# Routing stage of a four-layer transformer kernel: the next quad's rows normalised ahead of this quad's places, the shared sum one quad later

## Chip, cores and metric

The kernel runs on one core of a Trainium2 chip. The metric is the device time of one execution in microseconds. Engines: TensorE (PE), VectorE (DVE), ScalarE (ACT), GpSimd (POOL), and SyncE (SP), which only issues DMAs.

## What is computed

The reference runs four layers over x of 32 batches x 128 tokens x 128 channels. Each layer is an attention and a feed-forward part. The change lies in the feed-forward part of the second layer, a mixture of 16 experts with a capacity, here cut to its core; `x` is already layer-normalised when it comes in:

```python
logits = x_tokens @ router_w + router_b
probs = softmax(logits)
vals, idx = top_k(probs, 2)
vals = vals / (sum(vals) + 1e-09)
oh_e = one_hot(idx_flat, 16)
pos = (cumsum(oh_e, axis=0) * oh_e).sum(axis=1) - 1
within = pos < C
expert_inputs = zeros((16, C, 128)).at[idx_flat, pos_c].add(x_pair * within)
expert_outputs = mlp(expert_inputs, w_gate, w_up, w_down)
out = x + mlp(x, sw_gate, sw_up, sw_down) + gathered_and_weighted
```

`mlp` is `silu(h @ wg) * (h @ wu) @ wd`. The one with the `sw_` weights is the shared expert, which every token passes. C is 640 rows for each expert.

## The kernel before

Tokens lie on the partitions. The 32 batches are worked on four at a time; four batches are a quad, and there are eight quads (0 to 7). The program is a sequence of eight stages, one after the other, each written out for each engine: attention stages L0x, L0s, L1x, L2x and L3, the first layer's experts L0m, and the second layer's two expert stages: **L1a**, the routing stage, and **L1b**, which runs the 16 experts. Within a stage each engine has its own instruction queue, in order, and the engines wait for one another through semaphores (`signal`s that count up: `at(p, g, k)` is the count after step k of quad g).

In L1a each quad g passes these steps; numbers are lines of the kernel before:

- VectorE: `ln_stats` (1023) takes mean and variance of the quad's rows into `mv`; GpSimd: `rstd_steps` (536) makes `veps` and, by a power, `rstd`. `mv` and `rstd` have one buffer.
- VectorE: `normalise_rows` (1519) writes the normalised rows to one of two row buffers (`xnp`, by the quad's parity; rows named xn or arena).
- TensorE: `norm_t` (2022) transposes them; ScalarE copies the transposes out (766); TensorE: `logits` (1969).
- VectorE: `begin_route` (1319) takes the maximum (1326) and the difference `lg` (1328); ScalarE: exponentials (931).
- VectorE: `weigh` (1344) finds the two largest, their weights, and the running counts; TensorE: `counts` (2013).
- TensorE: the shared expert's hidden products (2039, 2040); ScalarE: Silu (939); VectorE: gated products `h_s` (1539); TensorE: the down product (2049) into a PSUM bank.
- VectorE: `place` (1385) works out the rows that the tokens go to, `places` (1412), and the shares (1415, 1417).
- GpSimd: `scatter` (554) sends the normalised rows to the experts' buffer in device memory by eight indirect DMAs (561), and keeps a copy of `places` (563).
- VectorE: the shared sum `lin` = down product + normalised rows (1545), then x + lin (1550).

GpSimd's queue for quad g is: rstd of quad g+1, then the scatter of quad g. TensorE's is: hidden products of g, counts of g, transposes and logits of g+1, down product of g. VectorE's for quad g is: weigh g, gated products g, place g, normalise g+1, sum g, begin_route g+1, x+lin g, statistics g+2. On VectorE quads 1 to 4 are a loop of two quads per turn, and quads 0, 5, 6 and 7 are straight code; on GpSimd quads 1 to 6 are such a loop. L1b starts on TensorE when SyncE has loaded the first tokens, for which it waits until all scatters have landed and x of the last quad is done.

Of the kernel before, what the change touches and what calls it, by code (L numbers as in the profile page):

```python
# [21 lines left out]
ALU = mybir.AluOpType  # L22
# [4 lines left out]
U = 4  # L27
# [63 lines left out]
def program(nc, a, out):  # L91
    ctx = ExitStack()
    with ctx:
# [94 lines left out]
        h_e = [arena1[0:FC, (2 + 2 * i) * SLOTS:(4 + 2 * i) * SLOTS] for i in (0, 1)]  # L188
        gate_s = arena1[0:FC, 0:2 * 512].rearrange("p (k t) -> p k t", k=2)
        h_s = arena1[0:FC, 1024:1024 + 2 * 512].rearrange("p (k t) -> p k t", k=2)  # L190
        xnp = lambda par: (xn[:], arena3[:, 0:512].rearrange("t (u c) -> t u c", u=U))[par]
        nTp = lambda par: (nT[:], arena3[:, 512:1024].rearrange("c (u t) -> c u t", u=U))[par]
        picked = arena1[:, 1536:1536 + 16 * D].rearrange("t (i n c) -> t i n c", i=2, c=D)
        clipped = arena1[:, 3072:3072 + U * D].rearrange("t (u c) -> t u c", u=U)
# [340 lines left out]
        def _(pool):  # L535
# [18 lines left out]
            def scatter(g, par):  # L554

                p = "L1a"
                if isinstance(g, int) and g == 0:
                    pool.wait_ge(zero_filled, 16)
                wait_apart(pool, places_done.at(p, g, 1), pool_passed)
                for i in range(2 * U):  # L560
                    pool.indirect_dma_start(to_experts, bass.IndirectOffsetOnAxis(ap=places[:, par, i:i + 1], axis=0),
                                            xnp(par)[:, i // 2, :], None, bounds_check=E1 * CAP - 1, oob_is_err=False).then_inc(scattered[par], 16)
                pool.tensor_copy(places_all[:, bass.ds(g * 2 * U, 2 * U)], places[:, par, :]).then_inc(places_kept.sem, 1)

            def routed(g, par, more, behind):
# [169 lines left out]
            for p in PHASES:  # L735
# [8 lines left out]
                elif p in TILED:  # L744
                    tiled_stage(p)
                elif p == "L3":
                    masked_stage()
                elif p == "L1a":
                    rstd_steps(p, 0, 0)
                    over_parities(pool, routed)  # L750
                elif p == "L1b":
                    continue
                elif p == "L0m":
                    rstd_steps(p, 0, 0)
                    over_parities(pool, sum_experts)
                else:
                    with pool.Fori(0, QUADS) as g:
                        rstd_steps(p, g, 0)
# [263 lines left out]
        def _(dve):  # L1022
# [496 lines left out]
            def normalise_rows(g, par):  # L1519

                p = "L1a"
                dve.wait_ge(*ln.got_rstd.at(p, g, 1))
                dve.wait_ge(*tr_ps.at(p, g, 0))
                if not isinstance(g, int) or g > 1:
                    wait_apart(dve, (scattered[par], 64 * g + (0, -64)[par]), dve_passed)
                    dve.wait_ge(*lin_done.at(p, g, -1))
                wait_apart(dve, ln.got_rstd.at(p, g, 1), dve_passed)
                for u in range(U):
                    last = dve.tensor_scalar(xnp(par)[:, u, :], x[:, g * U + u, :], ln.mv[:, u, 0:1], ln.rstd[:, u:u + 1], ALU.subtract, ALU.mult)
                last.then_inc(ln.normed.sem, 1)  # L1530

            def routed(g, par, more, behind, two_more=True):

                p = "L1a"
                state = weigh(p, g, E1)
                for k in (0, 1):
                    dve.wait_ge(*h_act.at(p, g, k + 1))
                    dve.wait_ge(*y_ps.at(p, g, 0))
                    dve.tensor_tensor(h_s[:, k, :], ps[0:FC, 2 + k, :], gate_s[:, k, :], ALU.mult).then_inc(h_dve.sem, 1)
                place(g, par, *state)  # L1540
                if more:
                    normalise_rows(g + 1, 1 - par)
                dve.wait_ge(*y_ps.at(p, g, 1))
                dve.wait_ge(*quad_done.at(p, g, 0))
                dve.tensor_tensor(lin[:], quad4(ps[:, 4, :]), xnp(par), ALU.add).then_inc(lin_done.sem, 1)
                if more:
                    begin_route(p, g + 1, E1)
                xs = x[:, bass.ds(g * U, U), :]
                dve.wait_ge(*lin_done.at(p, g, 1))
                dve.tensor_tensor(xs, xs, lin[:], ALU.add).then_inc(quad_done.sem, 1)  # L1550
                if more and two_more:
                    ln_stats(p, g + 2, 0, lambda u: x[:, (g + 2) * U + u, :])

            def hidden_product(e, c):

# [68 lines left out]
            for p in PHASES:  # L1624
# [35 lines left out]
                if p == "L1a":  # L1660
# [2 lines left out]
                    normalise_rows(0, 0)  # L1663
                    begin_route(p, 0, E1)
                    ln_stats(p, 1, 0, lambda u: x[:, U + u, :])
                    routed(0, 0, True, False)
                    with dve.Fori(0, QUADS // 2 - 2) as i:
                        routed(2 * i + 1, 1, True, True)
                        routed(2 * i + 2, 0, True, True)
                    routed(QUADS - 3, 1, True, True)  # L1670
                    routed(QUADS - 2, 0, True, True, False)
                    routed(QUADS - 1, 1, False, True)
                    continue
                if p == "L1b":
                    picks = chain(*(top_keys(n, n % 2, RING_LATE) for n in range(24, B)))
# [10 lines left out]
        def _(pe):  # L1686
# [335 lines left out]
            def norm_t(g, par):  # L2022

                p = "L1a"
                pe.wait_ge(*ln.normed.at(p, g, 1))
                pe.wait_ge(*nT_done.at(p, g, 0))
                transposes(p, g, xnp(par), tr_ps)

            def routed(g, par, more, behind):

# [168 lines left out]
```

## Time and profile before

| | us |
|---|---|
| median of 3 runs | 1951.7 |
| lowest and highest run | 1947.8, 1954.19 |
| the profiled execution's own time | 1957.33 |
| its span in the profile | 1955.5 |

| engine | busy us | share of the span |
|---|---|---|
| PE (TensorE matmuls) | 1613.4 | 83% |
| PEld (TensorE weight loads, beside PE) | 1130.2 | 58% |
| DVE (VectorE) | 1281.9 | 66% |
| ACT (ScalarE) | 747.3 | 38% |
| POOL (GpSimd) | 536.0 | 27% |

The profile is of one execution. Its time stands 5.6 us over the median of the runs, and a difference taken from it is set against 1957.33 before it is moved to the median. Shares are over all eight stages; the routing stage lies near 1107 to 1280 us of the span. In rows of the order of time, the first number is the start in us from the span's start, the second the length in us; x4 after a row says that four instructions are merged; in brackets stand the engine's idle time just before and what ended it.

### The profile page before, as it was taken

To read this page: it belongs to the slowest core of one execution; us is meant where nothing else is said; L and a number is where in the kernel's file an instruction comes from. 1 tells how busy PE (TensorE), PEld (TensorE's weight loads), DVE (VectorE), ACT (ScalarE), POOL (GpSimd) and SP (SyncE) were. 2 spreads that over 40 slices of the span, in tenths; PEclk is the share of its full clock that TensorE was granted. 3 is DMA by queue.
4 is the path that set the end of the run, shared out by engine and by line. 5 is a ranking of instruction groups with operands and counts; after the bars stand their busy time and mean duration, and the time that the engine had idled before them with its cause. 6 is when DMAs were issued, how large, how long until landed. Compare 5 with 4: busy or idle time off the path is not lost. (4 is left out here: it accounts for less than half of the span.)

```text
span 1955.5 us, 59010 instructions
## 1 busy us (share of the span) xinstructions
PE 1613.4 (83%) x22633; PEld 1130.2 (58%) x22633; DVE 1281.9 (66%) x5688; ACT 747.3 (38%) x1177; POOL 536.0 (27%) x704
## 2 busy tenths in 40 slices
PE   4999959998997999878999756579638989589995
PEld 2666624554555667655666544457415666467774
DVE  2556527787877998973565555569825776658863
ACT  2444413332324666553444222224213444244441
POOL 2111022211101333332221144410245451324433
PEclk9899958998998999985999766789857999789997
DMA  7200000000000000010000000035400000000000
GB/s 205 77 3 3 3 1 8 9 9 11 13 8 17 21 21 21 21 38 1 3 3 3 2 26 26 15 102 151 119 22 25 11 14 3 2 2 8 13 13 17
DMA packets 66733, 52.17 MB, mean 27 GB/s; under 512 B 6603, under 2 KB 59243, under 8 KB 66339
## 3 DMA queue, kind: packets, MB, share of 16 engines
q1 hardware_dynamic: 61219, 41.27, 7.5%
q0 software_dynamic: 4096, 6.86, 1.2%
q8 instruction: 180, 2.95, 0.6%
q14 instruction: 86, 0.70, 0.1%
q10 hardware_dynamic: 1152, 0.39, 0.1%
HBM read 33.26 MB, written 16.78 MB: 26 GB/s over the span
## 5 line engine op out<-in xcount | busy, mean ns | idle before, releaser
L1196 DVE TENSOR_REDUCE nm<-ps 128x8 f32<-128x616 f32 (+1 forms) x256 | 230.8, 902 | 246.4 <-PE ps L1889 239.8
L882 ACT ACTIVATE pt<-ps 77x2048 f32<-77x2048 f32 (+1 forms) x128 | 239.9, 1874 | 268.4 <-PE ps L1911 268.4
L1889 PE MATMUL ps<-arena 32*128 32x308 f32 (+1 forms) x1024 | 240.2, 548 | 27.5 <-DVE nm L1196 27.3
L1489 DVE MATCH_REPLACE8 arena<-top,arena 128x77 f32<-128x77 f32 x1024 | 214.7, 223 | 0.0
L1908 PE MATMUL ps<-arena 32*77 32x128 f32 (+1 forms) x4096 | 196.0, 309 | 16.2 <-ACT mT L795 16.2
L1908 PEld LDWEIGHTS ps<-arena 32*77 32x77 f32 (+1 forms) x4096 | 141.9, 170 | 62.8 <-ACT mT L795 34.5
L1212 DVE RECIPROCAL rcd<-ps 128x128 f32<-128x128 f32 x128 | 122.2, 955 | 53.0 <-PE ps L1925 50.7
L1491 DVE MAX8 top<-arena 128x8 f32<-128x77 f32 x1024 | 156.6, 223 | 0.1
L1925 PEld LDWEIGHTS ps<-pt,arena 77*32 77x32 f32 (+1 forms) x4096 | 107.9, 113 | 73.2 <-issue 72.3
L1925 PE MATMUL ps<-pt,arena 77*32 77x128 f32 (+1 forms) x4096 | 143.9, 283 | 6.9 <-DVE arena L1216 6.9
L1925 PE MATMUL ps<-pt,onesx 77*32 77x128 f32 (+1 forms) x4096 | 142.9, 282 | 0.0
L1996 PEld LDWEIGHTS ps<-arena 128*128 128x128 f32 x1024 | 126.1, 195 | 28.1 <-issue 28.1
L1889 PEld LDWEIGHTS ps<-arena 32*128 32x128 f32 x1024 | 84.7, 202 | 88.4 <-issue 74.2
L1911 PE MATMUL ps<-mT,rsel 32*77 32x128 bf16 (+1 forms) x2048 | 126.5, 227 | 0.0
L1996 PE MATMUL ps<-arena 128*128 128x128 f32 x1024 | 126.4, 278 | 0.0
L1925 PEld LDWEIGHTS ps<-pt,onesx 77*32 77x32 f32 (+1 forms) x4096 | 120.5, 114 | 0.8
L539 POOL TENSOR_SCALAR veps<-mv 128x4 f32<-128x4 f32 x64 | 12.4, 194 | 392.2 <-DVE mv L1032 390.7
L1689 PE MATMUL ps<-ident,xn 128*128 128x128 f32 x208 | 40.2, 325 | 94.9 <-POOL xn L590 69.3
L795 ACT ACTIVATE mT<-ps 128x128 bf16<-128x128 bf16 x128 | 35.7, 279 | 215.3 <-PE ps L1897 215.3
L624 POOL COPY arena<-arena 77x128 f32<-77x128 f32 (+1 forms) x96 | 23.8, 289 | 301.1 <-PE ps L1925 173.1
L842 ACT ACTIVATE pt<-ps 77x1024 f32<-77x1024 f32 x64 | 65.2, 1018 | 81.5 <-PE ps L1787 81.5
L1689 PEld LDWEIGHTS ps<-ident,xn 128*128 128x128 f32 x208 | 26.4, 162 | 110.9 <-issue 77.2
(268 smaller groups left out, 3164.1 us busy)
## 6 DMA issues: line engine op xcount, KB each, us to landing
arena<-aw_in SPq DMA_DIRECT2D x32, 308.0 KB, 3.0
to_experts<-zrow SPq DMA_DIRECT2D x1, 5120.0 KB, 26.8
arena<-to_experts SPq DMA_DIRECT2D x16, 320.0 KB, 3.2
of_experts<-arena SPq DMA_DIRECT2D x16, 320.0 KB, 2.7
arena<-ctx_in SPq DMA_DIRECT2D x2, 1232.0 KB
x_out<-x SPq DMA_DIRECT2D x8, 256.0 KB, 2.3
arena<-w_gate_in SPq DMA_DIRECT2D x16, 88.0 KB, 2.1
arena<-w_up_in SPq DMA_DIRECT2D x16, 88.0 KB, 2.1
```

The lines of the kernel that those rows point to most:

```text
L842: act.activation(to[:, u % 2, :], ps[0:SC, bank:bank + 2, :].rearrange("k b n -> k (b n)"), ACT.Exp).then_inc(done.sem, 1)
L882: act.activation(pt2[0:keys, u % 2, :], ps[0:keys, 0:GROUPS, :].rearrange("k b n -> k (b n)"), ACT.Exp, scale=8.0 ** -0.5).then_inc(exp_do ...
L1196: dve.tensor_reduce(nm[:, u, half * 2 * PER:(half + 1) * 2 * PER].rearrange("q (b h) -> q b h", b=2), ps[:, GROUPS:GROUPS + 2, 0:PER * key ...
L1212: dve.reciprocal(rcd[:], bankB[:, S:2 * S]).then_inc(rc_done.sem, 1)
L1489: last = dve.match_replace(dst[:, i, :], top8[:, i, :], src[:, i, :], SEEN)
L1491: last = dve.max(top8[:, i, :], src[:, i, :])
L1689: last = pe.transpose(dst[:, u * 128:(u + 1) * 128], src[:, u, :], ident[:])
L1889: last = pe.matmul(ps[:, GROUPS + b, 0:PER * keys], qt[par][rows(j), u * S:(u + 1) * S], of_keys(par)[rows(j), u].rearrange("c i k -> c (i ...
L1908: pe.matmul(ps[0:keys, j, i * S:(i + 1) * S], of_keys(par)[rows(j), u, i, :], qt[par][rows(j), u * S:(u + 1) * S], start=not own, stop=False)
L1911: last = pe.matmul(ps[0:keys, j, i * S:(i + 1) * S], rsel[rows(j), i:i + 1].to_broadcast([ROWS, keys]), mT[rows(j), u % 2, :], start=False ...
L1925: last = pe.matmul(bankB[rows(j), part * S:(part + 1) * S], onesx[0:keys, i, :] if part else vx[par][0:keys, u, h, :], pt2[0:keys, u % 2, ...
L1996: last = pe.matmul(psT[1][:, e % 2, u * D:(u + 1) * D], hT[:, e % 2, k, u * S:(u + 1) * S], w2[:, 2 * e + k, :], start=k == 0, stop=k == 1)
```

## The change

On VectorE the order within a quad becomes: weigh g, sum g-1, gated products g, normalise g+1, place g, begin_route g+1, statistics g+2, x+lin g-1. After the last quad its own sum and x+lin follow. There are three row buffers in place of two, taken by the quad's number modulo 3 (the third lies in arena3 at 1024), so the normalisation of quad g waits for the scatter and the sum of quad g-3 in place of g-2. VectorE's and GpSimd's loops over quads are written out as straight code. ScalarE's instructions are the same, TensorE's too but for the row buffer that the transposes read.

```diff
--- before.py
+++ after.py
@@ -188,7 +188,7 @@
         h_e = [arena1[0:FC, (2 + 2 * i) * SLOTS:(4 + 2 * i) * SLOTS] for i in (0, 1)]
         gate_s = arena1[0:FC, 0:2 * 512].rearrange("p (k t) -> p k t", k=2)
         h_s = arena1[0:FC, 1024:1024 + 2 * 512].rearrange("p (k t) -> p k t", k=2)
-        xnp = lambda par: (xn[:], arena3[:, 0:512].rearrange("t (u c) -> t u c", u=U))[par]
+        xnp = lambda g: (xn[:], *(arena3[:, i:i + 512].rearrange("t (u c) -> t u c", u=U) for i in (0, 1024)))[g % 3]
         nTp = lambda par: (nT[:], arena3[:, 512:1024].rearrange("c (u t) -> c u t", u=U))[par]
         picked = arena1[:, 1536:1536 + 16 * D].rearrange("t (i n c) -> t i n c", i=2, c=D)
         clipped = arena1[:, 3072:3072 + U * D].rearrange("t (u c) -> t u c", u=U)
@@ -559,7 +559,7 @@
                 wait_apart(pool, places_done.at(p, g, 1), pool_passed)
                 for i in range(2 * U):
                     pool.indirect_dma_start(to_experts, bass.IndirectOffsetOnAxis(ap=places[:, par, i:i + 1], axis=0),
-                                            xnp(par)[:, i // 2, :], None, bounds_check=E1 * CAP - 1, oob_is_err=False).then_inc(scattered[par], 16)
+                                            xnp(g)[:, i // 2, :], None, bounds_check=E1 * CAP - 1, oob_is_err=False).then_inc(scattered[par], 16)
                 pool.tensor_copy(places_all[:, bass.ds(g * 2 * U, 2 * U)], places[:, par, :]).then_inc(places_kept.sem, 1)
 
             def routed(g, par, more, behind):
@@ -747,7 +747,7 @@
                     masked_stage()
                 elif p == "L1a":
                     rstd_steps(p, 0, 0)
-                    over_parities(pool, routed)
+                    written_out(routed)
                 elif p == "L1b":
                     continue
                 elif p == "L0m":
@@ -1521,35 +1521,47 @@
                 p = "L1a"
                 dve.wait_ge(*ln.got_rstd.at(p, g, 1))
                 dve.wait_ge(*tr_ps.at(p, g, 0))
-                if not isinstance(g, int) or g > 1:
-                    wait_apart(dve, (scattered[par], 64 * g + (0, -64)[par]), dve_passed)
-                    dve.wait_ge(*lin_done.at(p, g, -1))
+                if g > 2:
+                    wait_apart(dve, (scattered[(g - 3) % 2], 128 * ((g - 3) // 2 + 1)), dve_passed)
+                    dve.wait_ge(*lin_done.at(p, g, -2))
                 wait_apart(dve, ln.got_rstd.at(p, g, 1), dve_passed)
                 for u in range(U):
-                    last = dve.tensor_scalar(xnp(par)[:, u, :], x[:, g * U + u, :], ln.mv[:, u, 0:1], ln.rstd[:, u:u + 1], ALU.subtract, ALU.mult)
+                    last = dve.tensor_scalar(xnp(g)[:, u, :], x[:, g * U + u, :], ln.mv[:, u, 0:1], ln.rstd[:, u:u + 1], ALU.subtract, ALU.mult)
                 last.then_inc(ln.normed.sem, 1)
 
-            def routed(g, par, more, behind, two_more=True):
+            def shared_sum(g):
 
                 p = "L1a"
+                dve.wait_ge(*y_ps.at(p, g, 1))
+                dve.wait_ge(*quad_done.at(p, g, 0))
+                dve.tensor_tensor(lin[:], quad4(ps[:, 4, :]), xnp(g), ALU.add).then_inc(lin_done.sem, 1)
+
+            def shared_added(g):
+
+                p = "L1a"
+                xs = x[:, g * U:(g + 1) * U, :]
+                dve.wait_ge(*lin_done.at(p, g, 1))
+                dve.tensor_tensor(xs, xs, lin[:], ALU.add).then_inc(quad_done.sem, 1)
+
+            def routed(g):
+
+                p, par = "L1a", g % 2
                 state = weigh(p, g, E1)
+                if g:
+                    shared_sum(g - 1)
                 for k in (0, 1):
                     dve.wait_ge(*h_act.at(p, g, k + 1))
                     dve.wait_ge(*y_ps.at(p, g, 0))
                     dve.tensor_tensor(h_s[:, k, :], ps[0:FC, 2 + k, :], gate_s[:, k, :], ALU.mult).then_inc(h_dve.sem, 1)
+                if g + 1 < QUADS:
+                    normalise_rows(g + 1, 1 - par)
                 place(g, par, *state)
-                if more:
-                    normalise_rows(g + 1, 1 - par)
-                dve.wait_ge(*y_ps.at(p, g, 1))
-                dve.wait_ge(*quad_done.at(p, g, 0))
-                dve.tensor_tensor(lin[:], quad4(ps[:, 4, :]), xnp(par), ALU.add).then_inc(lin_done.sem, 1)
-                if more:
+                if g + 1 < QUADS:
                     begin_route(p, g + 1, E1)
-                xs = x[:, bass.ds(g * U, U), :]
-                dve.wait_ge(*lin_done.at(p, g, 1))
-                dve.tensor_tensor(xs, xs, lin[:], ALU.add).then_inc(quad_done.sem, 1)
-                if more and two_more:
+                if g + 2 < QUADS:
                     ln_stats(p, g + 2, 0, lambda u: x[:, (g + 2) * U + u, :])
+                if g:
+                    shared_added(g - 1)
 
             def hidden_product(e, c):
 
@@ -1663,13 +1675,10 @@
                     normalise_rows(0, 0)
                     begin_route(p, 0, E1)
                     ln_stats(p, 1, 0, lambda u: x[:, U + u, :])
-                    routed(0, 0, True, False)
-                    with dve.Fori(0, QUADS // 2 - 2) as i:
-                        routed(2 * i + 1, 1, True, True)
-                        routed(2 * i + 2, 0, True, True)
-                    routed(QUADS - 3, 1, True, True)
-                    routed(QUADS - 2, 0, True, True, False)
-                    routed(QUADS - 1, 1, False, True)
+                    for g in range(QUADS):
+                        routed(g)
+                    shared_sum(QUADS - 1)
+                    shared_added(QUADS - 1)
                     continue
                 if p == "L1b":
                     picks = chain(*(top_keys(n, n % 2, RING_LATE) for n in range(24, B)))
@@ -2024,7 +2033,7 @@
                 p = "L1a"
                 pe.wait_ge(*ln.normed.at(p, g, 1))
                 pe.wait_ge(*nT_done.at(p, g, 0))
-                transposes(p, g, xnp(par), tr_ps)
+                transposes(p, g, xnp(g), tr_ps)
 
             def routed(g, par, more, behind):
 
```

How the rows move, on VectorE first. Before, in straight code, from the last steps of `place` of quad 5 to the weights of quad 6:

```order
L1406 TENSOR_TENSOR ex<-code,chosen 128x64
L1408 TENSOR_TENSOR lg<-ex,wt 128x64
L1412 TENSOR_SCALAR places<-chosen 128x8
L1415 TENSOR_REDUCE shares<-lg 128x4
L1417 TENSOR_TENSOR shares<-tmax,shares 128x4
L1529 TENSOR_SCALAR xn<-x,mv,rstd 128x128 x4
L1545 TENSOR_TENSOR lin<-ps,arena 128x512
L1326 TENSOR_REDUCE tmax<-ps 128x4
L1328 TENSOR_TENSOR lg<-ps,tmax 128x64
L1550 TENSOR_TENSOR x<-x,lin 128x512
L1026 BN_STATS stats<-x 128x6 x4
L1032 BN_AGGR mv<-stats 128x2 x4
```

The normalisation of quad 6 (1529) stands behind the places of quad 5, and the sum of quad 5 (1545) ahead of the logits' maximum of quad 6 (1326).

After the change, VectorE in quad 1, from the end of `weigh` to the start of `place`, and then from the places to the next quad's weights:

```order
L1380 TENSOR_TENSOR wt<-wt,tinv 128x64
L1537 TENSOR_TENSOR lin<-ps,xn 128x512
L1555 TENSOR_TENSOR arena<-ps,arena 88x512 x2
L1529 TENSOR_SCALAR arena<-x,mv,rstd 128x128 x4
L1392 TENSOR_SCALAR rank<-ps 128x64
```

```order
L1412 TENSOR_SCALAR places<-chosen 128x8
L1415 TENSOR_REDUCE shares<-lg 128x4
L1417 TENSOR_TENSOR shares<-tmax,shares 128x4
L1326 TENSOR_REDUCE tmax<-ps 128x4
L1328 TENSOR_TENSOR lg<-ps,tmax 128x64
L1026 BN_STATS stats<-x 128x6 x4
L1032 BN_AGGR mv<-stats 128x2 x4
L1544 TENSOR_TENSOR x<-x,lin 128x512
L1359 MAX best<-ex 128x8 x4
```

The sum (now 1537) is that of quad 0 and stands ahead of the gated products (now 1555) of quad 1; the normalisation (1529) of quad 2 stands ahead of all of `place`, and nothing but `place` stands between it and the logits' maximum of quad 2. x+lin (now 1544) of quad 0 comes last.

GpSimd before, the scatter of quad 0 and the loop's first half:

```order
L561 DMA to_experts<-xn,places 10240x128 x8
L563 COPY places_all<-places 128x8
L503 UNCONDITIONAL_BRANCH
L503 ISA
L87 REGISTER_ALU
L539 TENSOR_SCALAR veps<-mv 128x4
L542 TENSOR_TENSOR rstd<-veps,half_neg 128x4
L87 REGISTER_ALU
L561 DMA to_experts<-arena,places 10240x128 x8
```

GpSimd after, the same place:

```order
L561 DMA to_experts<-xn,places 10240x128 x8
L563 COPY places_all<-places 128x8
L539 TENSOR_SCALAR veps<-mv 128x4
L542 TENSOR_TENSOR rstd<-veps,half_neg 128x4
L561 DMA to_experts<-arena,places 10240x128 x8
L563 COPY places_all<-places 128x8
```

The loop's branch and register steps are gone; the order of the work is as it was: the scatter of one quad, then rstd of the quad after next, then the next scatter.

## Rows read from the trace of the kernel before

**Rows 1.** Busy time by engine, of the routing stage and of one straight-code quad.

```profile
core 0: us, PE busy (x) PEld busy (x) DVE busy (x) ACT busy (x) POOL busy (x), PEclk, DMA share, GB/s
1106.80:1280.00 173.20, 103.34 (x342) 68.42 (x342) 86.93 (x469) 35.33 (x47) 75.27 (x88) 0.65 0.06 20
...
1228.50:1247.96 19.46, 11.84 (x42) 8.35 (x42) 10.41 (x58) 4.50 (x6) 9.66 (x11) 0.68 0.06 18
```

**Rows 2.** Order of time, VectorE: the first and the last of eight places.

```profile
1127.07 0.17 DVE L1412 TENSOR_SCALAR places<-chosen 128x8 int32<-128x8 f32 x1
...
1266.63 0.16 DVE L1412 TENSOR_SCALAR places<-chosen 128x8 int32<-128x8 f32 x1
```

**Rows 3.** Order of time, VectorE, a quad in straight code.

```profile
1228.50 1.12 DVE L1529 TENSOR_SCALAR xn<-x,mv,rstd 128x128 f32<-128x128 f32 x4 [0.22 <-issue]
1237.62 0.69 DVE L1545 TENSOR_TENSOR lin<-ps,arena 128x512 f32<-128x512 f32 x1 [8.00 <-PE ps L2049]
...
1238.47 0.22 DVE L1328 TENSOR_TENSOR lg<-ps,tmax 128x64 f32<-128x64 f32 x1
...
1243.86 1.28 DVE L1539 TENSOR_TENSOR arena<-ps,arena 88x512 f32<-88x512 f32 x2
...
1247.21 0.17 DVE L1412 TENSOR_SCALAR places<-chosen 128x8 int32<-128x8 f32 x1
```

**Rows 4.** Order of time, TensorE and ScalarE's second Silu, a slower and a quicker quad.

```profile
1192.41 1.89 PE L1975 MATMUL ps<-rw,nT 128*128 128x16 f32 x8
...
1197.69 1.92 PE L2039 MATMUL ps<-nT,arena 128*88 128x512 f32 x2
...
1201.91 1.02 PE L2040 MATMUL ps<-nT,arena 128*88 128x512 f32 x2
...
1203.04 0.59 ACT L939 ACTIVATE arena<-ps 88x512 f32<-88x512 f32 x1 [0.39 <-PE ps L2040]
...
1232.09 1.89 PE L1975 MATMUL ps<-rw,nT 128*128 128x16 f32 x8
...
1240.53 1.02 PE L2040 MATMUL ps<-nT,arena 128*88 128x512 f32 x2
```

**Rows 5.** Order of time, GpSimd: an rstd, a first DMA, the last scatter.

```profile
1241.14 1.04 POOL L542 TENSOR_TENSOR rstd<-veps,half_neg 128x4 f32<-128x4 f32 x1
1248.24 1.09 POOL L561 DMA_INDIRECT to_experts<-xn,places  x1 [6.05 <-DVE places L1412]
...
1267.65 0.98 POOL L561 DMA_INDIRECT to_experts<-arena,places  x1 [8.86 <-DVE places L1412]
...
1277.56 0.21 POOL L563 COPY places_all<-places 128x8 int32<-128x8 int32 x1
```

**Rows 6.** Order of time, GpSimd in stage L2x: rstd behind a gather, straight code.

```profile
1428.06 1.00 POOL L581 DMA_INDIRECT arena<-of_experts,places  x1 [0.31 <-issue]
1429.13 0.19 POOL L539 TENSOR_SCALAR veps<-mv 128x4 f32<-128x4 f32 x1
1429.40 1.04 POOL L542 TENSOR_TENSOR rstd<-veps,half_neg 128x4 f32<-128x4 f32 x1
```

**Rows 7.** Order of time, stage L0m: a normalisation on VectorE that waits for rstd.

```profile
598.94 1.01 POOL L542 TENSOR_TENSOR rstd<-veps,half_neg 128x4 f32<-128x4 f32 x1
600.06 1.12 DVE L1038 TENSOR_SCALAR xn<-r,mv,rstd 128x128 f32<-128x128 f32 x4 [1.58 <-POOL rstd L542]
```

**Rows 8.** Order of time, TensorE: the first work of the expert stage.

```profile
1282.26 0.87 PE L2076 MATMUL ps<-ident,arena 128*128 128x128 f32 x3 [14.93 <-DMA arena<-to_experts]
```

**Rows 9.** Busy time by engine (as rows 1) during two trains of eight gathers, stage L2x.

```profile
1458.66:1468.90 10.24, 0.00 (x0) 0.00 (x0) 0.00 (x0) 0.00 (x0) 8.11 (x8) 0.50 0.16 45
1589.43:1599.67 10.24, 8.93 (x186) 6.39 (x184) 6.83 (x20) 5.16 (x9) 8.10 (x8) 1.00 0.09 25
```

**Rows 10.** Groups of instructions, routing stage, VectorE: busy us, mean ns.

```profile
L1373 DVE TENSOR_SCALAR sel<-rank 128x64 f32<-128x64 f32 x8 | 1.6, 196 | 0.3
L1338 DVE COPY earlier<-seen 128x16 f32<-128x16 f32 x8 | 1.4, 175 | 0.3
...
L1362 DVE COPY two<-best 128x8 f32<-128x8 f32 x8 | 1.4, 173 | 0.3
```

## Prediction

> **What bounds the kernel now.** I read the page's shares first. TensorE is busy most of the span, but the change touches one stage only, the routing stage, so I took that stage alone in the windows view [rows 1]: 173 us, in which no engine is busy for more than 60% of the time (TensorE 103 us, VectorE 87, GpSimd 75) and TensorE's granted clock is 0.65. A stage in which nobody is busy is bounded by waits, so the next view was the order of time of one quad, engine by engine. A quad is told by its `places` instruction, after which GpSimd may scatter. The first one starts at 1127.07 and the eighth at 1266.63 [rows 2]: 139.56 us for seven periods, 19.94 each; a quad in straight code takes 19.46 [rows 1].
>
> In that quad VectorE finishes the places, normalises the next quad at 1228.50 for 1.12 us, then stands still for 8.00 us until TensorE has the shared expert's product, sums it at 1237.62, and only then makes the logits' maximum and difference (ending 1238.69), although TensorE had the logits ready at 1233.98 [rows 3, 4]. From 1238.69 through x+lin, statistics, weights and the two gated products to 1245.14 are 6.45 us; from there to the end of `places` (1247.38) 2.24 us [rows 3]. GpSimd scatters meanwhile, and its rstd for the next quad ends at 1242.18, 5.8 us before it is used at about 1248 [rows 5]. So two delays sit on the loop: the sum queued ahead of the logits, and the places queued ahead of the normalisation.
>
> **The change, part by part.** Count from N, the start of a normalisation.
>
> *VectorE's own chain.* Logits are done at N+5.48 (1233.98 less 1228.50) [rows 3, 4]. With the sum gone from ahead of them, the difference ends 0.5 later, the 6.45 us follow, the older quad's sum adds 0.69 less 0.1 of overlap, and the next normalisation follows directly: 13.1 us. The places (2.24 us) now run while TensorE and ScalarE make the next logits (4.4 us from the normalisation's end), so they cost VectorE nothing; without that cover they would put 2.24 us back.
>
> *TensorE's chain.* From the logits' end TensorE does the down product and the next quad's hidden products. In one quad these end 8.63 us after the logits (1194.30 to 1202.93), in another 7.57 (1233.98 to 1241.55) [rows 4]. The second Silu starts 0.11 later and takes 0.59, the second gated product 0.04 and 0.68 (half of 1.28 and a little), and the normalisation's waits 0.2: a period of 5.48+10.25 = 15.7, or 14.7 in the quicker case. The down product also needs the older sum, which is now issued ahead of the gated products that it needs as well: no new wait.
>
> *GpSimd's chain, a new loop.* The normalisation now stands ahead of the places on VectorE, and waits for rstd. GpSimd makes that rstd after the whole scatter of the quad before. While rstd is missing, everything behind the normalisation waits: places, and with them the next scatter. The loop: end of places to first DMA 0.86; eight DMAs 9.91 (1267.65 to 1277.56, where the copy starts); copy 0.21 [rows 2, 5]; gap, veps and power 1.38, taken from straight code in a later stage (1429.06 to 1430.44) [rows 6]; rstd to a normalisation that waits for it 0.11 (599.95 to 600.06) [rows 7]. This normalisation has more waits to pass, and the 0.22 us before it at 1228.50 [rows 3] is the other bound, added to the 0.11; I take 0.25 in all. Normalisation 1.12; to the end of places 2.24. Sum **16.0 us**, bounds 15.8 and 16.1. It is the longest of the three, so GpSimd sets the period.
>
> *Edits at no cost.* The third row buffer moves the normalisation's wait from the scatter and sum two quads back to those three back, both over. The eight scatter DMAs, copy and rstd are the same in number; only the loop's register steps go. After the last places VectorE has x+lin of quad 6 and the sum and x+lin of quad 7 to do, three instructions of 0.69 [rows 3], 2.1 us, under the 10.8 us of the last scatter, which hides them. Straight code is more instructions to load; the quad of [rows 3] is straight already and beats the mean of the seven by 0.5 us (19.46 to 19.94), so I charge 0, with a gain of 0.5 a period as the other bound; that gain is in the chains already, which are built from straight quads.
>
> *Ends.* The first places come later by the normalisation moved ahead, 1.12+0.22 = 1.3. The last period has no normalisation behind the gated products and is TensorE's: 15.5+2.24 less (1.12+2.24) = 14.4, or 13.4. The tail is unchanged: scatter, landing, tokens loaded, TensorE at 1282.26 after 14.93 us idle [rows 8].
>
> **Sum:** 1.3 + 6 x 16.0 + 14.4 = 111.7 us in place of 139.6: 27.9 us off. The profiled execution took 1957.3 us, so 1929.4 like for like; it stands 5.6 above the median of the runs, 1951.7, which becomes **1923.8**.
>
> **A price from both sides.** What the trace of before hardly shows is GpSimd making descriptors while VectorE works, since VectorE mostly waits beside the scatter. A first DMA beside the normalisation took 1.09 us, one without it 0.98 [rows 5]. Of two trains of eight gathers in a later stage, one beside an idle VectorE and one beside a VectorE busy for 6.83 of 10.24 us, the busy time is 8.11 and 8.10 us [rows 9]. The near end is thus 0, the far end 0.11 for each of eight DMAs, 0.9 a period; I take 0, as the gathers are the nearest. The far end is 5.4 us in six periods, 1929.
>
> **Rivals.**
> 1. *TensorE stays at its lower clock and becomes the bound.* In the slow quad the first two hidden products took 1.92 us for two matmuls and the last two 1.02 [rows 4]: the granted clock rose from 1.2 to 2.4 GHz on the way. If it does not rise, four matmuls cost 0.9 a pair more: 1.8, a period of 17.5, and 1.3+6x17.5+16.2 = 122.5, 17.1 us off: 1934.6. For: granted clock 0.65 to 0.68 in the stage [rows 1]. Against: TensorE's idle stretch shortens, and both quads shown rose before the end.
> 2. *GpSimd is held by VectorE; slower.* Place: the scatter, beside which VectorE now works. Of its 10.41 us a quad [rows 1] all but 1.12 and 2.24 lies there: 7.0 us. If GpSimd stood for all of that, the period is 23.0, the stage 1.3+138+14.4 = 153.7: 14 us slower, 1966. It decides from 4.6 us a period (0.58 for each DMA), where the gain is gone. Against: [rows 9].
> 3. *Only VectorE's copies and scalar steps hold GpSimd.* The normalisation, beside which the DMA was 0.11 us longer, is such a step and has left the scatter; in its place come the weights' two copies and one tensor_scalar, 173, 196 and 175 ns [rows 10], 0.54 us a quad. If GpSimd stands for all of it the period is 16.5, 24.7 us off: 1927.0. The Trainium skill's page "SBUF — State Buffer", section "Who interferes with whom", states such a rule: a VectorE copy or tensor_scalar that reads and writes SBUF can hold the ports that GpSimd works through for its whole length, while a reduction does not. By that rule VectorE's 6.83 us beside the gathers, much of it reading PSUM, would have held nothing, so the gathers [rows 9] do not exclude this rival.
> 4. *Nothing is gained behind the stage,* because the expert stage starts on something else: 1951.7. For: little; against: TensorE's wait there ends on the token load, which waits for the scatters [rows 8].
>
> **How the numbers follow.** Forecast 0.65, rival 1 0.12, rival 2 0.05, rival 3 0.13, rival 4 0.05. A measurement of this kernel can tell about 0.3% (5.9 us) from no change. Faster 0.90 (forecast, rivals 1 and 3), same 0.05, slower 0.05. Range: the low end takes a period of 15.8 and a last one of 13.4 (109.5 us, 30 off: 1921.7) and the 3.9 by which the lowest run lies under the median: 1918. The high end is rival 1 and the 2.5 of the highest run: 1937. Rival 3 and the far end of the bound lie inside; rivals 2 and 4 are left out.
>
> **What would show it.** In the changed profile: VectorE's normalisation waits for GpSimd's rstd (idle before it, several tenths to 1.5 us a quad); the 8 us wait before the sum is gone; GpSimd's gap between the copy and veps is near 0.1; `places` are 16.0 us apart. Periods at 17 us with gated products waiting for Silu are rival 1; DMAs above 1.5 us are rival 2, some of 1.1 to 1.2 rival 3. Periods of 18 us or more, with rows of these kinds unchanged, would make the prediction wrong.

## The result and the profile after

The changed kernel takes 1933.65 us (median of 14 runs, 1927.04 to 1944.59) beside 1948.49 for the kernel before (14 runs, 1943.91 to 1965.39): a ratio of 0.9923, interval 0.99 to 0.9946, some 15 us off. The forecast was 1923.8, 27.9 off. The profiled execution took 1937.85 us. Ratios and their intervals, here and below, compare runs in the faster of two states and are no quotients of the medians; of the runs below three are in the slower state and left out, two of the six of the opened loop and one of the six of the same kernel cut. The head of the page of the profiled execution (engine, busy us, share, instructions) shows the same work as before:

```profile
span 1936.1 us, 58825 instructions
PE 1614.3 (83%) x22633; PEld 1129.2 (58%) x22633; DVE 1281.2 (66%) x5688; ACT 747.6 (39%) x1177; POOL 537.0 (28%) x704
```

The stage first, in order of time on VectorE (start, duration, what; idle before and what ended it in brackets): the first normalisation, places and normalisations of four quads, the last places.

```profile
1108.43 1.11 DVE L1529 TENSOR_SCALAR xn<-x,mv,rstd 128x128 f32<-128x128 f32 x4
...
1124.57 0.17 DVE L1412 TENSOR_SCALAR places<-chosen 128x8 int32<-128x8 f32 x1
1137.75 1.11 DVE L1529 TENSOR_SCALAR arena<-x,mv,rstd 128x128 f32<-128x128 f32 x4 [1.18 <-POOL rstd L542]
1140.93 0.16 DVE L1412 TENSOR_SCALAR places<-chosen 128x8 int32<-128x8 f32 x1
1154.34 1.11 DVE L1529 TENSOR_SCALAR xn<-x,mv,rstd 128x128 f32<-128x128 f32 x4 [1.30 <-POOL rstd L542]
1157.51 0.16 DVE L1412 TENSOR_SCALAR places<-chosen 128x8 int32<-128x8 f32 x1
1170.49 1.11 DVE L1529 TENSOR_SCALAR arena<-x,mv,rstd 128x128 f32<-128x128 f32 x4 [2.31 <-POOL rstd L542]
1173.67 0.16 DVE L1412 TENSOR_SCALAR places<-chosen 128x8 int32<-128x8 f32 x1
...
1222.57 0.17 DVE L1412 TENSOR_SCALAR places<-chosen 128x8 int32<-128x8 f32 x1
1236.81 0.17 DVE L1412 TENSOR_SCALAR places<-chosen 128x8 int32<-128x8 f32 x1
```

The places are 112.2 us from first to last where they were 139.56 [rows 2]; six periods of 16.1 to 16.6 and a last one of 14.24. Six of the seven normalisations behind the first wait for GpSimd's rstd, as the prediction said (1.18 to 2.31 us, where it said up to 1.5); quad 1's finds it ready. Between two normalisations, VectorE in the same view:

```profile
1141.30 0.16 DVE L1417 TENSOR_TENSOR shares<-tmax,shares 128x4 f32<-128x4 f32 x1
1142.80 0.22 DVE L1326 TENSOR_REDUCE tmax<-ps 128x4 f32<-128x64 f32 x1 [1.34 <-PE ps L1984]
...
1144.54 0.66 DVE L1544 TENSOR_TENSOR x<-x,lin 128x512 f32<-128x512 f32 x1
...
1148.46 0.68 DVE L1537 TENSOR_TENSOR lin<-ps,arena 128x512 f32<-128x512 f32 x1
1150.44 0.69 DVE L1555 TENSOR_TENSOR arena<-ps,arena 88x512 f32<-88x512 f32 x1 [1.30 <-ACT arena L939]
1152.36 0.69 DVE L1555 TENSOR_TENSOR arena<-ps,arena 88x512 f32<-88x512 f32 x1 [1.23 <-ACT arena L939]
```

The sum (now 1537) stands in its place with no idle time ahead of it: the 8.00 us of [rows 3] are gone. GpSimd in the same stretch, a scatter, the rstd behind it, and the next scatter's first DMA:

```profile
1141.96 1.08 POOL L561 DMA_INDIRECT to_experts<-arena,places  x1 [4.46 <-DVE places L1412]
1143.35 0.98 POOL L561 DMA_INDIRECT to_experts<-arena,places  x1 [0.30 <-issue]
1144.63 1.41 POOL L561 DMA_INDIRECT to_experts<-arena,places  x1 [0.30 <-issue]
1146.34 0.97 POOL L561 DMA_INDIRECT to_experts<-arena,places  x1 [0.30 <-issue]
...
1152.41 0.21 POOL L563 COPY places_all<-places 128x8 int32<-128x8 int32 x1
1152.71 0.19 POOL L539 TENSOR_SCALAR veps<-mv 128x4 f32<-128x4 f32 x1
1152.98 1.04 POOL L542 TENSOR_TENSOR rstd<-veps,half_neg 128x4 f32<-128x4 f32 x1
1158.55 1.09 POOL L561 DMA_INDIRECT to_experts<-arena,places  x1 [4.52 <-DVE places L1412]
```

GpSimd stands still for 4.5 us only while the normalisation and the places run that it waits for itself: the loop of the prediction closes here. Rstd follows the copy after 0.1 us (1152.62 to 1152.71). The third DMA, which starts 0.09 us behind VectorE's x+lin at 1144.54, takes 1.41 us, not 0.97; that period is 16.58 us where the next is 16.16.

So far 26.1 us have gone: from the first normalisation to the last places 128.4 us, where it was 154.4 (1112.2 to 1266.63). From there to the first gather of L2x are 140.9 us (141.1 before): the expert stage passes all of it on. Then L2x, from its first gather to its last exponential (882), takes 286.2 us, not 274.2, and the last stage 272.2, not 273.6; the profile of before also entered the stage 3.8 us later. Sum: -26.1 -0.2 +12.0 -1.4 -3.8 = -19.5, the difference of the spans (19.4). **What the stage gained and the total lacks was given back in L2x,** a stage that the change does not touch.

### The profile page after: what moved, and what is told of

The parts are those of the page before. It is cut to its first block, busy times and chain, and to the rows that moved or that the text cites. A ratio compares the mean times of both kernels' runs of the same rounds, so it can differ in the third digit from the quotient of the medians.

```text
span 1936.1 us, 58825 instructions
## 1 busy us (share of the span) xinstructions
PE 1614.3 (83%) x22633; PEld 1129.2 (58%) x22633; DVE 1281.2 (66%) x5688; ACT 747.6 (39%) x1177; POOL 537.0 (28%) x704
## 4 chain that ended last, share of the span: by engine, by line
PE 66%; DVE 13%; issue 9%; POOL 6%; ACT 5%; DMA 1%; DVEq 0%; SPq 0%; POOLq 0%; ACTq 0%
PE ps L1934 12%; PE ps L1898 9%; PE ps L1917 7%; PE ps L1993 4%; PE ps L2005 4%; PE ps L1794 3%; PE ps L2075 3%; DVE arena L1489 3%; ACT arena L788 3%; PE ps L1811 2%; PE ps L1885 2%; PE ps L1869 2%; POOL to_experts L561 2%; PE ps L1698 2%; PE ps L1879 2%
## 5 line engine op out<-in xcount | busy, mean ns | idle before, releaser
L1898 PE MATMUL ps<-arena 32*128 32x308 f32 (+1 forms) x1024 | 244.8, 557 | 27.7 <-DVE nm L1196 27.7
L1917 PE MATMUL ps<-arena 32*77 32x128 f32 (+1 forms) x4096 | 199.9, 314 | 16.9 <-ACT mT L795 16.9
```

The lines of the kernel that those rows point to most:

```text
L1898: last = pe.matmul(ps[:, GROUPS + b, 0:PER * keys], qt[par][rows(j), u * S:(u + 1) * S], of_keys(par)[rows(j), u].rearrange("c i k -> c (i ...
L1917: pe.matmul(ps[0:keys, j, i * S:(i + 1) * S], of_keys(par)[rows(j), u, i, :], qt[par][rows(j), u * S:(u + 1) * S], start=not own, stop=False)
```

## Experiments

Two questions: does each part do in the stage what the prediction says, and whose are the 12 us of L2x? In what follows "places" is the time from the first to the last of the eight.

**The straight code alone.** VectorE's order as before; the third buffer and straight code stay.

```diff
                 state = weigh(p, g, E1)
-                if g:
-                    shared_sum(g - 1)
...
+                place(g, par, *state)
                 if g + 1 < QUADS:
                     normalise_rows(g + 1, 1 - par)
-                place(g, par, *state)
+                shared_sum(g)
                 if g + 1 < QUADS:
                     begin_route(p, g + 1, E1)
+                shared_added(g)
...
-                if g:
-                    shared_added(g - 1)
...
-                    shared_sum(QUADS - 1)
-                    shared_added(QUADS - 1)
```

> The order of work on VectorE is that of the kernel before; only the straight code and the third row buffer stay. Theory A (the stage's gain comes from the two moves, and passes on to the whole time): places first to last 139.6 us become about 136 (0.9 us less in each of the four quads that were a loop), total 3 to 4 us less than before, within the noise. Theory B (straight code alone gives much of the gain): more than 10 us less. Theory C (the attention stage L2x behind the expert stage gives time back, whatever shortened the routing stage): its length, 274 us in the profile of before and 286 in that of the change, is near 274 here, since its start hardly moves.

1952.03 us, ratio 1.0006 (0.998 to 1.0032); places 136.0 us. The stage is 3.6 us shorter, 0.5 a period, which is the bound that the prediction set for straight code, and the total shows nothing of it. L2x took 286.4 us here: with VectorE's order as before, as long as in the change, so theory C's 274 falls.

**The normalisation ahead alone.** The sum and x+lin of a quad stand behind its places as before.

```diff
-                if g:
-                    shared_sum(g - 1)
...
                     normalise_rows(g + 1, 1 - par)
                 place(g, par, *state)
+                shared_sum(g)
                 if g + 1 < QUADS:
                     begin_route(p, g + 1, E1)
+                shared_added(g)
...
-                if g:
-                    shared_added(g - 1)
...
-                    shared_sum(QUADS - 1)
-                    shared_added(QUADS - 1)
```

> Normalisation ahead of the places, the shared sum of the same quad as before (behind the places, ahead of the logits' maximum). Theory A: the period is VectorE's: 5.5 to the logits, 3.6 to the down product's end, 0.6 sum, 0.5, 6.45 to the gated products: 16.6 us in place of 19.9; places first to last 115 to 118 us; total 20 to 23 us less than before. If the sum's place were what matters, the period would stay above 18. Theory C: the stage's gain is as in A, but the total gains 8 to 12 us less than the stage does.

1936.72 us, ratio 0.9925 (0.9897 to 0.9953); places 115.3 us. VectorE (columns as above):

```profile
1188.19 0.69 DVE L1537 TENSOR_TENSOR lin<-ps,xn 128x512 f32<-128x512 f32 x1 [4.95 <-PE ps L2054]
1195.79 1.11 DVE L1529 TENSOR_SCALAR arena<-x,mv,rstd 128x128 f32<-128x128 f32 x4
1198.97 0.16 DVE L1412 TENSOR_SCALAR places<-chosen 128x8 int32<-128x8 f32 x1
```

Here the sum waits for TensorE (4.95 us, not 8.00) and rstd is in time. This part alone takes 20.7 of the 23.8 us between 136.0 and 112.2. The total did not fall by the 20 to 23 us of theory A: the stage is 24.2 us shorter than before and the total, by means, 13.5, as theory C has it.

**The sum one quad behind alone.** The normalisation stands behind the places as before.

```diff
+                place(g, par, *state)
                 if g + 1 < QUADS:
                     normalise_rows(g + 1, 1 - par)
-                place(g, par, *state)
```

> The shared sum one quad behind, the normalisation behind the places as before. Theory A: rstd is early again, the period is TensorE's 15.7 (14.7) and the places 2.24 with 0.3 of waits: 17.2 to 18.2; places first to last 121 to 128 us; VectorE does not wait for rstd; total 12 to 19 us less than before. Theory C: the total gains 8 to 12 us less than the stage.

1934.27 us, ratio 0.992 (0.9889 to 0.9952); places 124.5 us, 11.5 off. The parts do not add up (20.7 + 11.5 against 23.8): with both, GpSimd's loop is the longest, and the second part brings 3.1 us. Here the total kept nearly all: by means 13.0 us of the 15.1 that the stage lost, so theory C does not hold for this kernel.

**GpSimd's loop opened.** In the change, rstd of quad g+2 goes between the sixth and the seventh DMA of the scatter of quad g.

```diff
                 for i in range(2 * U):
+                    if i == 6 and g + 2 < QUADS:
+                        rstd_steps("L1a", g + 2, 0)
...
-                if more:
-                    rstd_steps("L1a", g + 1, 0)
+                if g == 0:
+                    rstd_steps("L1a", 1, 0)
```

> The changed kernel, but GpSimd makes the rstd of quad g+2 between the sixth and the seventh DMA of the scatter of quad g. Theory A (GpSimd's loop scatter, rstd, normalisation, places sets the period of 16.2 us): the wait for rstd goes, the period becomes TensorE's, 14 to 15.5 us; places first to last 99 to 107 us in place of 112.2; total 5 to 13 us less than the change. Rival (VectorE or TensorE set the period anyway): places first to last stay within 2 us of 112. Theory C: the stage gains as in A, L2x is longer than 274 us, and the total moves by less than the stage.

**1906.27 us** (median of 4 runs, 1896.4 to 1918.95; the two left out took 1926.76 and 1934.74), ratio 0.9773 (0.9723 to 0.9824), where the change has 0.9923 (0.99 to 0.9946): faster than both kernels. Places 96.0 us, periods of 13.9 and a last one of 12.66, below all that was expected (99 to 107, 14 to 15.5). Against the change the total fell by 27 us, more than the 5 to 13 expected and more than the places did (16.2), though L2x took 278.0 us: of theory C the length of L2x came, the loss did not. Order of time, VectorE and then GpSimd:

```profile
1142.28 0.69 DVE L1557 TENSOR_TENSOR arena<-ps,arena 88x512 f32<-88x512 f32 x1 [1.11 <-ACT arena L941]
1142.89 1.10 DVE L1531 TENSOR_SCALAR xn<-x,mv,rstd 128x128 f32<-128x128 f32 x4
1146.05 0.16 DVE L1414 TENSOR_SCALAR places<-chosen 128x8 int32<-128x8 f32 x1
```

```profile
1139.59 0.97 POOL L563 DMA_INDIRECT to_experts<-arena,places  x1 [0.30 <-issue]
1140.63 0.19 POOL L539 TENSOR_SCALAR veps<-mv 128x4 f32<-128x4 f32 x1
1140.91 1.04 POOL L542 TENSOR_TENSOR rstd<-veps,half_neg 128x4 f32<-128x4 f32 x1
1142.15 1.07 POOL L563 DMA_INDIRECT to_experts<-arena,places  x1 [0.20 <-issue]
1143.52 1.13 POOL L563 DMA_INDIRECT to_experts<-arena,places  x1 [0.30 <-issue]
1144.65 0.21 POOL L565 COPY places_all<-places 128x8 int32<-128x8 int32 x1
1147.08 0.99 POOL L563 DMA_INDIRECT to_experts<-arena,places  x1 [2.22 <-DVE places L1414]
```

Rstd ends at 1141.95, 0.9 us before the normalisation, which no longer waits; the gated products wait for Silu, so the chain through TensorE and ScalarE is the longest now. Nothing but the place of rstd was moved, so GpSimd's loop did set the change's period.

**Is the stage's gain whole at the end of L1b?** The kernel before and the change, both cut behind L1b: attention and feed-forward of the last two layers are left out, and x is stored.

```diff
-PHASES = ["L0x", "L0s", "L0m", "L1x", "L1a", "L1b", "L2x", "L3"]
+PHASES = ["L0x", "L0s", "L0m", "L1x", "L1a", "L1b"]
...
-            with sp.Fori(0, QUADS) as g:
-                sp.wait_ge(*quad_done.all("L3", g))
+            for sem in ye_stored:
+                sp.wait_ge(sem, 16 * E1 // 2)
...
```

> The kernel before, cut off behind the expert stage L1b: stages L2x and L3 are left out, x is stored as it stands then. Its time is the reference for e6. Where the stages behind carry most of the scatter between executions, the runs of this one lie closer together than those of the whole kernel (which span some 15 us).

> The changed kernel, cut off in the same way. Theory A (routing stage worth 26 us, all of it lost behind the expert stage down to the 15 us measured): this one is 24 to 28 us faster than e5. Rival D (the stages ahead of the routing stage, or the expert stage, run longer in the change, by its code or its buffers): it is 13 to 19 us faster than e5, and the routing stage is 26 us shorter in its profile all the same.

1413.82 us (5 runs, 1410.01 to 1416.23) and 1388.87 us (1386.56 to 1392.53): 24.95 off, by means 24.1: the stage's gain is whole at the end of L1b, and rival D (13 to 19) falls. By means the whole kernels differ by 15.1 (1949.7 and 1934.6). The loss behind the cut is 9.0 us with a standard error of 2.6 (spreads 5.6 and 5.3 over 14 runs each, 2.7 and 2.4 over 5): a loss on the average run, too, if less than the 12 us of the two profiles.

**The same two kernels profiled again,** with no edit.

> The kernel before, once more, for its stages alone. Theory C1 (the length of L2x is a matter of the single execution: where TensorE's granted clock falls and rises): L2x is not 274 us again but one of the lengths seen with other kernels, 278 or 286. Theory C2 (the length of L2x belongs to the kernel): 274 again, within 1 us.

> The changed kernel, once more, for its stages alone. C1: L2x another length than 286 us is likely; C2: 286 again, within 1 us. In both the routing stage's places are 112 us from first to last, within 1 us.

L2x took 279.8 us in the kernel before and 272.0 in the change: the opposite order of the first pair. The places took 139.6 us in the kernel before and 110.2 in the change, not the change's 112 to within 1 us: its last period was 12.64 us. The page's rows of TensorE's clock over 40 slices, and the windows from L2x's first gather on (100 to 140 us, then 180 to 260; columns as in [rows 1]), of the change's first profile:

```profile
PEclk9899958998998999995999867699658888689997
```

```profile
1477.70:1517.70 40.00, 36.05 (x683) 25.62 (x675) 25.78 (x70) 16.55 (x21) 21.66 (x28) 0.87 0.06 15
...
1557.70:1637.70 80.00, 73.52 (x1373) 52.34 (x1375) 49.27 (x118) 32.99 (x40) 24.15 (x34) 0.86 0.02 6
```

and of its second, the same code:

```profile
PEclk9899968998998999996998967789759989689996
```

```profile
1480.60:1520.60 40.00, 36.46 (x769) 27.26 (x769) 29.48 (x73) 16.47 (x20) 20.73 (x31) 0.96 0.05 12
...
1560.60:1640.60 80.00, 71.59 (x1438) 52.78 (x1430) 52.96 (x129) 32.50 (x39) 22.20 (x36) 0.91 0.02 4
```

TensorE is busy for the same time in the first stretch and gets 769 matmuls done in place of 683, at a granted clock of 0.96 in place of 0.87. The whole of L2x in the two executions, in the same view:

```profile
1377.73:1663.90 286.17, 218.29 (x3932) 153.72 (x3936) 153.88 (x398) 94.53 (x112) 123.28 (x167) 0.77 0.07 18
```

```profile
1380.57:1652.53 271.96, 203.83 (x3932) 145.29 (x3936) 153.93 (x394) 94.61 (x112) 123.08 (x167) 0.82 0.08 19
```

The same 3932 matmuls keep TensorE busy for 218.29 us at a mean granted clock of 0.77 and for 203.83 at 0.82, and the time in which it is idle is the same, 67.9 and 68.1 us. In all eleven profiles of whole kernels that idle time is 67.6 to 68.3 us, while L2x takes 272.0 to 286.4: its length is TensorE's busy time, which goes with the clock, and the 14 us between the two belong to the execution and not to the code. They are not noise of any size, though. Time of every fourth exponential of L2x, in us after the first gather:

```
change, first profile     44.9  92.6 117.2 147.8 175.1 206.0 233.3 263.7 286.2
kernel before, second     44.9  92.6 117.3 147.8 175.1 206.0 233.3 263.7 279.8
change, second profile    44.9  88.8 113.5 141.5 167.2 198.1 225.4 252.6 272.0
```

Two different kernels follow one path to within 0.1 us for 260 us, and one kernel takes two paths.

**Does the length of L2x follow the code or the moment?** The change, with a pause ahead of L1b: 2, 4 or 6 small transfers in SyncE's queue before the first token load, each waited for.

```diff
+            for n in range(6):
+                sp.dma_start(pause[:, :], ident[:]).then_inc(paused, 16)
+                sp.wait_ge(paused, 16 * (n + 1))
```

> The change with a pause ahead of L1b: two small transfers, one waited for after the other, in SyncE's queue before the first token load, an estimated 2.1 us each (the landings of small transfers in the profiles of the kernel before), so some 4 us. Theory (how long L2x takes is set by the clock pattern that an execution meets, and hangs on when L2x begins): the total doesn't follow the pause; it may stay at the change's 1934 or come out below it, and the profile's L2x has one of the lengths seen (272 to 286 us). Rival (the loss behind the stage belongs to the change's code): the mean is 1934 + 4 = 1938 us.

> The same with four transfers, some 8.5 us. Theory: total not at 1934 + 8.5, L2x again one of the lengths seen. Rival: 1942.5 us.

> The same with six transfers, some 13 us; then L2x is entered about 12 us before the kernel before does it (25 us earlier without a pause). Theory: total not at 1934 + 13, L2x one of the lengths seen. Rival: 1947 us. Both: the places stay 112 us from first to last.

| | pause as measured, us | median of runs | ratio to before, interval | by means against before | L2x in the profile |
|---|---|---|---|---|---|
| change | 0 | 1933.65 | 0.9923, 0.99 to 0.9946 | -15.1 | 286.2 |
| 2 transfers | 3.2 | 1939.18 | 0.9915, 0.988 to 0.9949 | -15.8 | 286.3 |
| 4 transfers | 6.4 | 1932.43 | 0.9896, 0.9855 to 0.9937 | -19.3 | 274.9 |
| 6 transfers | 9.5 | 1938.88 | 0.9914, 0.9885 to 0.9944 | -15.1 | 283.5 |

The pause is real (last places to L2x's first gather: 144.1, 147.3 and 150.4 us, not 140.9), and shorter than the estimate of 2.1 us a transfer. The rival wants 1:1, so -11.9, -8.7 and -5.6 by means; measured are 3.9, 10.6 and 9.5 less, with standard errors of some 3.5 (spreads of 5.3 to 8.1 over 6 to 14 runs on the one side, 5.6 and 5.8 over 14 and 20 on the other). So by means a pause of 6 or 9 us costs the total nothing that can be seen, and the loss does not stay with the change's code (by medians, each against its own kernel before, the 9.5 us cost 3.8). But the theory in its plain form falls as well: with two and four transfers L2x's first gather starts at 1381.0 and 1380.2 us of the span, and L2x takes 286.3 and 274.9 us; in the change's second profile it starts at 1380.6 and takes 272.0. The moment in the span does not fix the path.

**The opened loop, cut behind L1b** like the pair above.

> The kernel with GpSimd's rstd between the sixth and the seventh transfer of a scatter, cut behind L1b like e5 and e6 (attention and the output are left out, x is stored). Its places took 96.0 us from first to last in the whole kernel, 16.2 fewer than the change's. Theory (all that the stage gains reaches the end of L1b): 1388.9 - 16 = 1373 us, 1371 to 1375. Rival (part of it is lost between the stage and the end of L1b): above 1378 us.

1368.0 us (median of 5 runs, 1365.26 to 1378.1; the one left out, which is the profiled one, took 1390.12), 45.8 less than the kernel before cut in the same way. The stage accounts for 43.0 of it: from the first normalisation to the last places 111.4 us in the opened loop's whole profile, against 154.4. It came out 3 us under the range of the first theory, which counted the places alone; the first places also come 0.7 us sooner after the first normalisation than the change's (15.40 and 16.14), and the rest is within the scatter of the runs. The rival falls: nothing is lost between the stage and the end of L1b. In the whole kernel 43.0 are left (1949.31 to 1906.27), by means 43.4 of 43.1. So the opened loop, whose stage is shorter still than the change's, shows no loss in L2x, if with a standard error of some 5 us (a spread of 9.3 over 4 runs).

## Why the prediction was right, and where it missed

- **The bound of the stage.** VectorE held by the sum and by the places: shown, each part alone shortens it, and with both the waits are gone from the rows.
- **GpSimd's new loop.** 16.0 us were predicted, bounds 15.8 to 16.1. In the undisturbed period: places' end to first DMA 0.88 (0.86 predicted), DMAs to the copy 10.00 (9.91), copy to the end of rstd 1.62 (1.59), rstd to normalisation 0.32 (0.25), normalisation and places 3.34 (3.36): 16.16. The opened loop shows that it is the bound. Two of the six periods are 16.6, as a DMA there meets x+lin (1.41 and 1.42 us).
- **TensorE's chain** (14.7 to 15.7) was too long: the opened loop, which it bounds, runs at 13.9. Its 5.48 us from normalisation to logits came from transposes and logits at the lower clock; in the opened loop they are 4.13 (1128.98 to 1133.11). It did not matter, as GpSimd's loop was longer.
- **Ends.** First places +1.3 predicted, +1.26 measured (16.14 less 14.88); last period 14.4 and 14.24, but 12.64 in the change's second profile, under the low bound of 13.4, so the first agreement is luck in part. **The stage:** 27.9 off predicted; 26.1 in the profile, 24.95 between the cut kernels. The miss is six periods at 16.3 in place of 16.0.
- **The price from both sides.** Zero was taken for VectorE beside GpSimd's descriptors; the far end, 0.11 for each DMA, was above what it came to on average (0.89 us in six periods) but below what one DMA can lose: 0.45. The 1.09 us of [rows 5] was not the normalisation's doing: in the changed kernel's profile a DMA right behind rstd on GpSimd takes 1.08 with VectorE idle beside it (1174.69 to 1175.77, VectorE idle from 1174.20 to 1176.00), and the first DMA of the last scatter, which has the copy ahead of it and no rstd, takes 0.99 (1237.83). The gathers of [rows 9] could not show the cost that came: x<-arena,shares,x, the step beside them with two inputs in SBUF, was over or nearly over, or had not begun, when each of them started.
- **Rivals.** 2: in the change's two profiles no DMA took more than 1.43 us, short of this rival's 1.5, but above the 1.1 to 1.2 of rival 3: a size for which the prediction had no sign. 3: the copies and scalar steps of the weights left the DMAs beside them at 0.97 to 0.98, and what held GpSimd was a tensor_tensor step that reads and writes SBUF only, x+lin. That is not the end of this rival's kind of step: in the opened loop a DMA that began 0.12 us behind a step of the normalisation took 1.13 (1143.52). The rule on copies and tensor_scalar in the Trainium skill's page "SBUF — State Buffer", section "Who interferes with whom", did not decide here. The prediction's remark that by this rule nothing was held beside the gathers [rows 9] overlooked one step of its kind, a cast of 0.25 us (1593.42); the gather that began 0.04 us behind it took 0.99, as the others did. The same section states that a VectorE instruction with two inputs in SBUF contends with a GpSimd instruction that reads SBUF; the trace agrees, 1.41 us in place of 0.97 for the DMA behind x+lin, if the indirect DMA's reading of the places is such a read. 1: the waits of the gated products for Silu are there (1.30 and 1.23 us in the rows shown), but the wait for rstd stands behind them and ends later, so TensorE at its lower clock did not set the period.
- **Luck in the range.** The range reaches to 1937 for rival 1 alone, and 1933.65 lies within 1 us of that rival's 1934.6. The rows show that its mechanism did not set the time: the stage gained about what was forecast, and the rest was lost elsewhere. That the time lies in the range is luck.
- **The step that failed** is the one in the sum that moves the stage's gain to the end of the kernel unchanged: everything behind the stage was held at the time of the profile of before. Of 24 to 26 us, some 9 came back behind the expert stage on average, so that 15 were left. In the profiles the place is L2x: the last stage takes 272.1 to 273.7 us in all eleven of whole kernels. Rival 4 had the direction, nothing gained behind the stage, for another reason (the expert stage did pass all on). The mechanism shown is that L2x has paths of 272 to 286 us, set by TensorE's granted clock in an execution. Why the change's runs lose more there on average stays open: neither the straight code by itself (the sum-behind kernel has it, its L2x took 278.4 and its total lost 2 us of 15) nor the change's order by itself (by means the loss is gone with 6 or 9 us of pause, and in the opened loop) is the cause.

## What to carry to other kernels

When a step is moved ahead of another on one engine, walk round every loop that now passes through it: here the loop normalisation, places, scatter, rstd came out of that, gave the period to 2% (16.0 for 16.3 on average), and pointed to the next gain (rstd within the scatter, 0.9773). In a kernel whose TensorE clock is granted in changing patterns, a gain in one stage is to be checked at the end of that stage with a cut kernel, since the stages behind can give back a third of it (here 9 of 24 us, and in the opened loop nothing that shows); and a range should hold that.

## What the runs showed of the hardware

- A GpSimd indirect DMA that begins while VectorE runs x+lin (a tensor_tensor of 128x512, both inputs and the output in SBUF, 0.66 to 0.69 us long) takes longer by nearly what x+lin has left. In the change's profile it took 1.42 us when it began 0.08 us behind x+lin's start, 1.37 at 0.15 and 1.20 at 0.35, where 0.97 is usual; a DMA that began 0.19 us ahead of x+lin kept 0.97 (1161.21).
- L2x's clock path of an execution repeats between kernels to 0.1 us over 260 us, while the same code's second profile differs by 14 us. All eleven profiles of whole kernels begin L2x alike, 45 us at a granted clock of 0.50; the windows of the change's two:

```profile
1377.70:1422.70 45.00, 13.38 (x77) 7.10 (x77) 11.17 (x44) 5.05 (x9) 20.01 (x23) 0.50 0.21 52
```

```profile
1380.60:1425.60 45.00, 13.38 (x77) 7.11 (x77) 10.50 (x40) 5.12 (x9) 20.03 (x23) 0.50 0.21 52
```
